# List of tiles in the gate stage's end, last row weights by ScalarE, shared part fetched in pieces

**Profiler page.** How to read it: one execution, slowest core, us unless ns; L and a number is a source line. 1 busy time by engine, 2 the same in 40 slices (tenths; PEclk the granted TensorE clock), 3 DMA queues, 4 the chain that set the end, 5 groups by cost and what they waited for, 6 DMA issues and landing times. The chain is left out here.

```text
span 2044.8 us, 32540 instructions
## 1 busy us (share of the span) xinstructions
PE 1733.3 (85%) x9034; PEld 1339.0 (65%) x9034; DVE 1495.6 (73%) x2670; ACT 1243.8 (61%) x2396; POOL 1234.3 (60%) x1049
## 2 busy tenths in 40 slices
PE   5664359998999999998999966898873999999965
PEld 3332136676667666766667645776662999999964
DVE  4789648887888878887888847576532777777743
ACT  3533448877787877777787735233111888888850
POOL 1345557775777667775777720166573777777762
PEclk9766679999999999999999988898896999999987
DMA  7665396656865676656755434264234999999995
GB/s 262 246 243 187 149 350 247 218 177 214 289 224 176 201 274 237 209 183 214 239 202 177 165 117 173 91 210 171 97 110 134 245 253 249 252 252 244 244 224 171
DMA packets 218437, 425.39 MB, mean 208 GB/s; under 512 B 20240, under 2 KB 145168, under 8 KB 205664
## 3 DMA queue, kind: packets, MB, share of 16 engines
q1 hardware_dynamic: 184576, 382.39, 54.9%
q0 software_dynamic: 33792, 42.23, 11.5%
HBM read 247.07 MB, written 177.48 MB: 208 GB/s over the span
## 5 line engine op out<-in xcount | busy, mean ns | idle before, releaser
L983 POOL TENSOR_TENSOR mam_s<-mam_s,hb 128x512 f32<-128x512 f32 x256 | 329.0, 1285 | 223.1 <-DVE hb L931 162.8
L1921 POOL DMA_INDIRECT s_ya<-y_s,xs_nat x192 | 306.6, 1597 | 129.5 <-issue 53.8
L975 POOL TENSOR_TENSOR hb<-mam_s,bcs 128x512 f32<-128x512 f32 x256 | 327.8, 1281 | 58.2 <-DMA mam_s<-s_mam 58.0
L926 DVE TENSOR_TENSOR_SCAN hps<-hps,hb 128x512 f32<-128x512 f32 x256 | 310.1, 1211 | 16.1 <-POOL hb L975 15.7
L778 PE MATMUL ops<-pt_s,v_s 128*128 128x512 f32 x512 | 270.5, 610 | 17.5 <-DVE o_s L910 15.1
L902 DVE TENSOR_REDUCE nmax<-sps 128x1 f32<-128x512 f32 x256 | 176.9, 691 | 108.8 <-PE sps L42 104.3
L841 ACT ACTIVATE p_s<-sps,nmax 128x512 f32<-128x512 f32 x256 | 175.7, 686 | 127.2 <-DVE nmax L902 125.5
L866 ACT ACTIVATE hps<-mam_s,a_neg 128x512 f32<-128x512 f32 x256 | 177.3, 692 | 71.9 <-DVE hb L931 43.4
L40 PE MATMUL ups<-wo_s,o_s 128*128 128x512 f32 x256 | 200.5, 783 | 3.5 <-DVE xa L921 3.4
L847 ACT ACTIVATE p_s<-p_s,rinv 128x512 f32<-128x512 f32 x256 | 187.5, 732 | 0.6 <-DVE rinv L906 0.6
L931 DVE TENSOR_TENSOR hb<-hps,bcs 128x512 f32<-128x512 f32 x256 | 171.9, 672 | 0.0
(11 more groups left out here) (301 smaller groups left out, 4756.2 us busy)
## 6 DMA issues: line engine op xcount, KB each, us to landing
s_xs<-blank SPq DMA_DIRECT2D x64, 1040.0 KB, 6.7
w_nat<-in_L_ffn_w SPq DMA_DIRECT2D x192, 256.0 KB, 4.2
wq_s<-s_wq SPq DMA_DIRECT2D x64, 512.0 KB, 4.4
bcs<-s_bc SPq DMA_DIRECT2D x64, 512.0 KB, 4.5
wo_s<-s_wo SPq DMA_DIRECT2D x32, 1024.0 KB, 7.3
xs_nat<-s_xs SPq DMA_DIRECT2D x96, 260.0 KB, 4.6
s_wo<-wo_sp SPq DMA_DIRECT2D x4, 2048.0 KB, 6.6
s_xk<-xk SPq DMA_DIRECT2D x4, 2048.0 KB, 7.6
```

Source lines behind the costliest of these rows:

```text
L926: dve.tensor_tensor_scan(hps[k % HP][:], hps[k % HP][:], hb[:, k % HB], 0.0, ALU.mult, ALU.add)\
L975: pool.tensor_tensor(hb[:, k % HB], mam_s[:, DTU, k % KT], bcs[:, n, 0], ALU.mult).then_inc(m_dbu, 1)
L983: pool.tensor_tensor(y, y, hb[:, k % HB], ALU.add).then_inc(m_add, 1)
L1921: pool.indirect_dma_start(scr.ya[t.r], bass.IndirectOffsetOnAxis(x_nat[:, t.q, c, TOK:TOK + 1].bitcast(U32), 0), y_s[:, t.f, c], None, com ...
```

**Timings so far.**

| | us |
|---|---|
| median of 3 runs (2041.38 to 2048.51) | 2045.32 |
| profiled execution, time | 2046.53 |
| profiled execution, span | 2044.8 |
| TensorE busy | 1733.3 (85%) |
| VectorE busy | 1495.6 (73%) |
| ScalarE busy | 1243.8 (61%) |
| GpSimd busy | 1234.3 (60%) |

**Task.**

```python
def _L0_ffn_ref(hidden_states, gate_w, gate_bias, fc1_w, fc2_w, w1, w2, shared_up_w, shared_down_w):
    H, LAT, INTER, E, G, TOPK_G, TOP_K = (512, 256, 256, 32, 4, 2, 8)
    ...
    wsel = jnp.take_along_axis(scores, topi, axis=1)
    wsel = wsel / wsel.sum(-1, keepdims=True) * ROUTED_SCALE
    cw = jnp.zeros((T, E), jnp.float32).at[jnp.arange(T)[:, None], topi].add(wsel)
    x_lat = x @ fc1_w.T
    h = relu2(jnp.einsum('tl,eil->eti', x_lat, w1))
    h = h * cw.T[:, :, None]
    y_lat = jnp.einsum('eti,eli->tl', h, w2)
    routed = y_lat @ fc2_w.T
    shared = relu2(x @ shared_up_w.T) @ shared_down_w.T
    return (shared + routed).reshape(orig_shape)
```

**Patch.** It makes three edits. The table is computed inside the gate stage, in its last batch: the product that counts the rows is placed between the shared part's last two products, the chain of VectorE operations (`tile_list`, the same operations as before) between two additions of the shared part, and the constants are made at the stage's start. The weight column of the last batch's rows is copied by ScalarE instead of GpSimd. The four fetches of the shared part are issued by SyncE behind tiles 15, 31, 47 and 63 instead of behind the last.

```diff
@@ gate_route_shared, gpsimd
-                        pool.tensor_copy(xr[:, q, s, CW:CW + 1], cw8[:, q, s, k:k + 1]).then_inc(tail_ok, 1)
-                        tails += 1
-                        pool.wait_ge(tail_ok, tails)
+                        if b < B - 1:
+                            pool.tensor_copy(xr[:, q, s, CW:CW + 1], cw8[:, q, s, k:k + 1]).then_inc(tail_ok, 1)
+                            tails += 1
+                            pool.wait_ge(tail_ok, tails)
+                        else:
+                            pool.wait_ge(tail_ok, tails)
+                            pool.wait_ge(tail2, k * ST + s + 1)
                         pool.indirect_dma_start(scr.xs, bass.IndirectOffsetOnAxis(sidx[:, q, s, k:k + 1], 0),
                                                 xr[:, q, s], None).then_inc(row_st[s], 16)
@@ gate_route_shared, scalar
             batches(act, first_body, body)
+            act.wait_ge(slot_ok, B)
+            for k in range(TOPK):
+                for s in range(ST):
+                    act.wait_ge(row_st[s], 16 * ((B - 1) * TOPK + k))
+                    act.copy(xr[:, (B - 1) % 2, s, CW:CW + 1], cw8[:, (B - 1) % 2, s, k:k + 1]).then_inc(tail2, 1)
@@ gate_route_shared, vector
                 for s in range(1 if f is not None else 0, ST):
                     add_shared(g_, s)
+                    if f is None and s == 1:
+                        tile_list()
+            def tile_list():
...
+                step(dve.memset(one[:], 1.0))
+                dve.wait_ge(cnt_ps, 1)
+                step(dve.tensor_copy(count[:], pos[:, 0:E]))
...
+                dve.sem_inc(place_ok, 1)
+                dve.wait_ge(map_ps, 1)
+                dve.tensor_copy(g.table[:], pos[0:1, P:P + 2 * TILES]).then_inc(table_ok, 1)
@@ gate_route_shared, tensor
                 if f is not None:
                     places(g_)
+                else:
+                    pe.wait_ge(slot_ok, B)
+                    pe.matmul(pos[:, 0:E], ones[:], mc[:, ST], start=True, stop=True).then_inc(cnt_ps, 1)
                 shared_down(g_, 3)
+                if f is None:
+                    pe.wait_ge(place_ok, 1)
+                    pe.matmul(pos[0:1, P:P + TILES], col[:, 0:1], ident[:, 0:TILES], start=True, stop=True)
+                    pe.matmul(pos[0:1, P + TILES:P + 2 * TILES], col[:, 1:2], ident[:, 0:TILES], start=True, stop=True)\
+                        .then_inc(map_ps, 1)
@@ sparse_experts, sync
-            sp.wait_ge(table_ok, 1)
-
             def body(t, done, last):
...
                 sp.dma_start(x_nat[:, t.q], scr.xs[bass.ds(row, SLOTS)].rearrange("(c p) f -> p c f", p=P))\
                     .then_inc(x_in[t.q], 16)
+                if t.j % 16 == 15 and t.j // 16 < dm.B:
+                    sp.dma_start(g.part[:, t.j // 16], scr.part[t.j // 16]).then_inc(g.p_in[t.j // 16], 16)
 
             every_tile(body)
-            for b in range(dm.B):
-                sp.dma_start(g.part[:, b], scr.part[b]).then_inc(g.p_in[b], 16)
@@ sparse_experts: the count, the chain of the table, its products and GpSimd's constants are removed
```

More of the change, by code:

```diff
@@ L1052, in gate_route_shared @@
         xr = sb("xr", [P, 2, ST, ROW])
+        lane_i = sb("lane_i", [P, 2], I32)
+        lane = sb("lane", [P, 2])
+        limit_i = sb("limit_i", [P, 8], I32)
+        limit = sb("limit", [P, 8])
+        over = sb("over", [P, E, 8])
+        one = sb("one", [P, E])
+        need = sb("need", [P, E])
+        upto = sb("upto", [P, E])
+        count = sb("count", [P, E])
+        tmp = sb("tmp", [P, 4, E])
+        col = sb("col", [P, 8])
         mc = g.mc
@@ L1084, in gate_route_shared @@
                  "pos_ps slot_ok tail_ok f_ps f_hi u_ps r_ok h_ok h_hi h_lo d_ps d_ok chain low0 low1 zero_ok z_st lgt_ok "
-                 "x2_st").split()
+                 "x2_st cnt_ps mchain place_ok map_ps table_ok tail2").split()
         (c_in, x_in, y_in, z_ok, var1, std1, sz_ok, yt_ps, g1, x2_ok, var2, std2, xn_ok, t_ps, xt_hi, xt_lo, l_ps, sc_ok,
          mk_ok, pos_ps, slot_ok, tail_ok, f_ps, f_hi, u_ps, r_ok, h_ok, h_hi, h_lo, d_ps, d_ok, chain, low0,
-         low1, zero_ok, z_st, lgt_ok, x2_st) = [ctx.enter_context(nc.semaphore("g_" + n)) for n in names]
+         low1, zero_ok, z_st, lgt_ok, x2_st, cnt_ps, mchain, place_ok, map_ps, table_ok, tail2) = [ctx.enter_context(nc.semaphore("g_" + n)) for n in names]
         xb_in = [ctx.enter_context(nc.semaphore(f"g_xb_in{q}")) for q in range(ST)]
@@ L1159, in _ @@
             pool.iota(first_i[:], [[REGION, E]], base=1, channel_multiplier=0).then_inc(low0, 1)
-            pool.wait_ge(low0, 3)
+            pool.iota(lane_i[:], [[P, 2]], base=0, channel_multiplier=1).then_inc(low0, 1)
+            pool.iota(limit_i[:], [[SLOTS, 8]], base=0, channel_multiplier=0).then_inc(low0, 1)
+            pool.wait_ge(low0, 5)
             pool.tensor_copy(first[:], first_i[:]).then_inc(low1, 1)
+            pool.tensor_copy(lane[:], lane_i[:]).then_inc(low1, 1)
+            pool.tensor_copy(limit[:], limit_i[:]).then_inc(low1, 1)
             pool.memset(zero[:], 0.0).then_inc(zero_ok, 1)
@@ L1278, in _ @@
             dve.wait_ge(c_in, 16)
-            dve.wait_ge(low1, 3)
+            dve.wait_ge(low1, 5)
             dve.memset(mc[:, 0], 0.0).then_inc(low0, 1)
-            dve.wait_ge(low0, 4)
+            dve.wait_ge(low0, 6)
             def square(g_, j):
@@ L1378, in add_shared, with step, settled @@
                 dve.tensor_tensor(xb[:, s], xb[:, s], dn[s % 2][:], ALU.add).then_inc(d_ok, 1)
+            def tile_list():
+                m = [0]
+                def step(ins):
+                    m[0] += 1
+                    ins.then_inc(mchain, 1)
+                def settled():
+                    dve.wait_ge(mchain, m[0])
+                first_at, e_at, row_at, w_at = 2, 3, 1, 0
+                c_ = lambda i: col[:, i:i + 1]
+                dve.wait_ge(low1, 5)
+                step(dve.memset(one[:], 1.0))
+                dve.wait_ge(cnt_ps, 1)
+                step(dve.tensor_copy(count[:], pos[:, 0:E]))
+                settled()
+                step(dve.tensor_tensor(over[:], count[:].unsqueeze(2).to_broadcast([P, E, 8]),
+                                       limit[:].unsqueeze(1).to_broadcast([P, E, 8]), ALU.is_gt))
+                settled()
+                step(dve.tensor_reduce(need[:], over[:], axis=AX_X, op=ALU.add))
+                settled()
+                step(dve.tensor_tensor_scan(upto[:], one[:], need[:], 0.0, ALU.mult, ALU.add))
+                settled()
+                step(dve.tensor_scalar(tmp[:, 0], upto[:], lane[:, 0:1], None, ALU.is_le))
+                settled()
+                step(dve.tensor_tensor(tmp[:, 1], tmp[:, 0], need[:], ALU.mult))
+                step(dve.tensor_reduce(c_(e_at), tmp[:, 0], axis=AX_X, op=ALU.add))
+                settled()
+                step(dve.tensor_reduce(c_(first_at), tmp[:, 1], axis=AX_X, op=ALU.add))
+                step(dve.tensor_scalar(c_(w_at), c_(e_at), float(E - 1), None, ALU.min))
+                settled()
+                step(dve.tensor_tensor(c_(first_at), lane[:, 0:1], c_(first_at), ALU.subtract))
+                step(dve.tensor_scalar(c_(e_at), c_(e_at), float(REGION), None, ALU.mult))
+                settled()
+                step(dve.tensor_scalar(c_(first_at), c_(first_at), float(SLOTS), None, ALU.mult))
+                settled()
+                step(dve.tensor_tensor(c_(row_at), c_(e_at), c_(first_at), ALU.add))
+                settled()
+                step(dve.tensor_scalar(c_(row_at), c_(row_at), float(E * REGION), None, ALU.min))
+                settled()
+                dve.sem_inc(place_ok, 1)
+                dve.wait_ge(map_ps, 1)
+                dve.tensor_copy(g.table[:], pos[0:1, P:P + 2 * TILES]).then_inc(table_ok, 1)
@@ L1652, in sparse_experts @@
         y_s = sb("y_s", [P, 4, C, L])
[L1653 to L1665, removed]
         wps = [ps("wt0"), ps("wt1")]
@@ L1669, in sparse_experts @@
         yps = [ps("y0"), ps("y1")]
[L1670 to L1674, removed]
+        names = ("wt_ps x_ps w_hi w_lo x_hi x_lo z_ps r_ok h_ok hh_ok hl_ok y_ps y_out").split()
+        (wt_ps, x_ps, w_hi, w_lo, x_hi, x_lo, z_ps, r_ok, h_ok, hh_ok, hl_ok, y_ps, y_out) = sems = [nc.alloc_semaphore("e_" + n) for n in names]
         w_in = [nc.alloc_semaphore(f"e_w_in{q}") for q in range(4)]
@@ L1682, in _ @@
         def _(sp):
-            sp.wait_ge(table_ok, 1)
             def body(t, done, last):
-                e = sp.value_load(table[0:1, bass.ds(t.j, 1)], min_val=0, max_val=E - 1)
-                row = sp.value_load(table[0:1, bass.ds(t.j + TILES, 1)], min_val=0, max_val=E * REGION)
+                e = sp.value_load(g.table[0:1, bass.ds(t.j, 1)], min_val=0, max_val=E - 1)
+                row = sp.value_load(g.table[0:1, bass.ds(t.j + TILES, 1)], min_val=0, max_val=E * REGION)
                 if t.j >= 4:
@@ L1750, in down @@
```

(1 more changed line is left out.)

**Forecast.** GpSimd's scatters, then the making of the tile list, then GpSimd's late finish were taken to set the end where the change acts. 5.8 + 5.3 + 4.6 - 1.2 = 14.5 us gave 2030.8 us, range 2024 to 2038 us.

**Outcome.** The edit hardly moved the run time (-0.38%).

| | before | after |
|---|---|---|
| median of 20 runs, us | 2044.56 | 2037.37 (2032.06 to 2042.41) |
| ratio of the times | | 0.9962, 95% interval 0.9952 to 0.9972 |
| span of the profiled execution, us | 2044.8 | 2035.3 |

The kernel is 7.2 us faster. The forecast was 14.5 us, 2030.8 us; the measured time lies at the upper edge of its range.

The account below looks back on a forecast made before the run.

Parts of the forecast that it names:

- Row weights by ScalarE: Last batch's scatters: ScalarE takes GpSimd's weight copy, so each of 32 takes 1.27 us instead of 1.45; 5.8 us won.
- The list in the gate stage: Between gate and tile stages: making the tile list hides under the scatters and SyncE fetches at once; 5.3 us won.
- The tail without the burst: Tile stage's end: without the four 1 MB fetches there, GpSimd's 4.88 us idle falls to the usual 0.30; 4.6 us won.
- Pieces in the tile stage: Tile stage, TensorE fully busy: the four 1 MB fetches are mostly absorbed by fetching tiles ahead; 1.2 us lost for all.
- The strongest way to the other side: Tile stage: DMA queues have no room, each piece stalls tiles about 4.9 us; 20 us lost against 15.7 won, 2049 us.

**Why the forecast of 14.5 us was half right.**

The measured gain is 7.2 us (ratio 0.9962, interval 0.9952 to 0.9972; 0.9955 on a second chip). Its cause is the gate stage's end, which the change shortened by 10.9 us: with the list of tiles made in the gate stage and ScalarE copying the last row weights, but the shared part still fetched in one burst, the kernel took 2036.85 us on the second chip, 11.8 us less than before and no more than the whole change (2039.36 us). The rest of the forecast did not come, because the 4 MB of the shared part cost the tile stage at least as much in pieces as they had cost in one burst.

**Row weights by ScalarE: right.** The step was that a scatter without a copy on GpSimd takes 1.27 us instead of 1.45, 5.8 us for 32. The 32 scatters took 42.6 us instead of 48.0, 5.4 us less: they follow each other every 1.31 us on the mean instead of every 1.50, and the first starts 0.5 us later, after a wait of 0.87 us for ScalarE's copy. With this edit on top of the list the time fell by 0.0030 of the kernel before, 6.1 us.

**The list in the gate stage: right.** The step was 5.3 us. From the last scatter's end to the first weight fetch it was 10.7 us, and is 5.2. With this edit alone the kernel was 5.7 us faster (ratio 0.9972, 0.9959 to 0.9984). The list was ready 21.3 us before the last scatter ended.

**The tail without the burst: right in kind, about right in size.** The step was that GpSimd loses 4.88 us of idle time behind the four fetches and gets 4.6 back. With only 64 KB left of each piece the stretch from the first weight fetch to the last scatter-add took 426.3 us; in three profiles with the burst it took 430.0, 431.3 and 429.5. The burst cost 3.2 to 5.0 us. What the pieces then cost took this gain away again.

**Pieces in the tile stage: this is the step that failed.** It said "Weights and rows are fetched tiles ahead, so 1 MB at a time should mostly be absorbed; I allow 1.2 us for all four". With the four pieces in, the stretch took 431.0 and 430.4 us, with them emptied 426.3: they cost 4.2 to 4.7 us. The timed runs put it higher, at 9.0 us by the medians and 11 us with some 5 to either side by the ratios (0.9955 against 0.9902). The profile of the emptied kernel was its slowest execution of six, which accounts for much of that difference; the executions of one kernel differ by 10 us and more.

TensorE shows the cost more cleanly than the end of the stage, where GpSimd's last scatter-adds hide part of it. Time from the first weight fetch to the end of TensorE's last product and to the end of the last scatter-add of the tile stage, one profile each, us:

| kernel | shared part in this stage | last product | last scatter-add |
|---|---|---|---|
| before | one burst at the end | 417.5 | 430.0 |
| list alone | one burst at the end | 416.9 | 429.5 |
| list and ScalarE's copies | one burst at the end | 418.2 | 431.3 |
| the whole change | 4 x 1 MB | 419.2 | 431.0 |
| the same, profiled again | 4 x 1 MB | 418.6 | 430.4 |
| sixteen pieces | 16 x 256 KB | 419.2 | 431.9 |
| pieces emptied | 4 x 64 KB | 412.7 | 426.3 |
| pieces doubled | 4 x 2 MB | 427.8 | 441.4 |

Against the kernel with the pieces emptied the burst costs TensorE 4.2 to 5.5 us, the pieces 5.9 to 6.5, twice the bytes 15.1. The forecast named the facts that speak against it, a TensorE busy for 96.00 of 96.00 us and a DMA share of 1.06, and still took it that fetches which run tiles ahead have slack for four pieces, without a measured figure for it. The true slack can be counted in the trace, as the time from the issue of a tile's weights to TensorE's transposes of that tile's rows (mean of the tiles named, us):

| tiles | before | changed | changed, again | burst kept | emptied | doubled |
|---|---|---|---|---|---|---|
| 8 to 15 | 11.6 | 11.9 | 11.3 | 11.7 | 11.8 | 12.9 |
| 16 to 23 | 10.5 | 7.4 | 9.6 | 10.2 | 9.6 | 11.2 |
| 24 to 31 | 10.4 | 7.3 | 9.6 | 9.7 | 8.5 | 10.7 |
| 32 to 47 | 10.1 | 12.2 | 7.6 | 9.0 | 7.6 | 11.2 |
| 48 to 63 | 10.3 | 10.4 | 7.7 | 8.3 | 7.5 | 12.8 |
| 64 to 79 | 9.0 | 7.3 | 7.5 | 7.5 | 7.4 | 7.9 |

The lead shrinks in every one of these kernels, though not at the same pace, and no mean of 8 or 16 tiles is below 7.3 us, of which 4 us are the weights' landing. It shrinks with the pieces emptied too, and there TensorE waits for fetches for no more than 0.8 us behind the start. What holds the fetches back is there in all: SyncE waits before a fetch of rows for a scatter-add to land, 118.5 us in all in the kernel before and 122.6 us in the changed one. So at 7 to 8 us of lead the stage still runs at full speed, but has little left for a landing that comes late. In the first profile of the changed kernel the first piece took most of it (GpSimd waited 5.7 us for a landing), and the second made TensorE wait for 2.79 us. The lead is no store that is used up once: behind that stall, with TensorE at the lower clock, it was back at 12.2 us, and shrank again. In the second profile the lead shrinks more evenly, and the longest wait for a fetch is 1.5 us. TensorE's waits for fetches in the stage, without its start, sum to 4.1 and 4.6 us in the two profiles of the changed kernel, 0.8 us with the pieces emptied and 10.1 us with them doubled.

The Trainium skill, page "DMA: Bandwidth & Descriptors", section "Queues, rings and completion order", says that each DMA engine takes turns, packet by packet, between the queues that have work for it. The waits behind the pieces (5.69 and 3.04 us) agree: a scatter-add of GpSimd's queue lands late while a fetch of SyncE's has the engines too.

Cutting did not help: with sixteen pieces of 256 KB GpSimd's longest wait for a landing was 2.4 us, but the stretch took 431.9 us and the kernel 0.9964 of the time before. With 8 MB instead of 4 the stretch took 441.4 us and the kernel was no faster than before (1.0002). So the cost goes with the bytes, at 8 MB somewhat faster than they grow, and not with the number of pieces. How much of it comes from the shared DMA engines and how much from SyncE issuing in order, behind its wait for a scatter-add, stays open: no run fetched the pieces from another engine's queue.

**The strongest way to the other side**, each of four pieces stalling the tiles by the 4.9 us of the whole burst, did not come: all four together cost 4.2 to 4.7 us in the stretch and 9.0 us by the medians, between a fifth and a half of its 20.

The sum with the measured terms is 5.4 + 5.5 + 4.0 - 4.4 = 10.5 us, with 4.0 as the middle of the burst's cost and 4.4 as that of the pieces'. The stretches of the two first profiles give 5.4 + 5.5 - 1.0 = 9.9. The medians gave 7.2 us (5.7 to 9.8 by the interval) and, on the second chip, 9.3 us (6.4 to 12.3), so both sums are a little high for the first chip. By the medians of the second chip the whole change is 2.5 us slower than the same kernel with the burst kept; with that for the last two terms the sum is 10.9 - 2.5 = 8.4 us, inside both intervals, though the 2.5 us are not clear of the noise.

**What to carry to other kernels.**

Work that only waits at a stage's boundary (a list that the next stage needs, a small copy between two DMA issues) is worth what its rows say to within half a microsecond when it is moved under work of another engine: 10.9 us here for 11.1 forecast. Moving bytes out of a burst into a busy stage is another matter: measure the lead of the fetches in the trace (issue to use, tile by tile) instead of counting buffers, ask which transfer's landing holds it back, and where the DMA share stands at 1 already, as here, give every byte a price (here 5.9 to 6.5 us of TensorE for 4 MB). A cheap test is to leave the bytes out and keep the issue; here it told that 4 MB cost 4 us or more, as pieces or as the burst.

**What the runs showed of the hardware.**

- A wait of 2.79 us by TensorE was followed by 6 us at a granted clock of 0.50, the lower level, and 0.73 on the mean of 12 us (74 matmuls instead of 106). The 32 missing matmuls, at 12 / 106 us each, are 3.6 us on top of the wait. With the pieces doubled, the windows of 12 us with waits of 2.92 and 2.73 us in them had a mean of 0.86 and 0.79, and one with a wait of 2.21 us had 1.00. In the changed kernel's profile on the second chip no wait for a fetch was over 1.5 us behind the stage's start, and the clock stayed at 1.00 in the window of 385 us. The Trainium skill, page "TensorE: Matmul & The Clock Gate", section "What's actually happening", says that the throttled clock is the rule and activity lifts it; the trace agrees, with 0.50 behind the idle time and 1.00 before it.
- The mean rate of the DMA engines does not tell whether they have room. With the pieces emptied the tile stage moved 249 GB/s, in the trace of before the burst behind the tiles' fetches reached 372 GB/s over 5 us (1972 to 1977 us), and still 4 MB more in the tile stage (256 instead of 249 GB/s over 385 us) took 49 matmuls' time from TensorE.
